# A new instruction order for the middle periods of a fused gated-linear-attention and mixture-of-experts block

### Which function is being tuned?

```python
def attention(x, ...):
    xn = rmsnorm(x, ln1_w)
    q = xn @ Wq;  k = xn @ Wk * scaling;  v = xn @ Wv;  g = xn @ Wg + bg
    gk = log_sigmoid(xn @ Wkg1 @ Wkg2 + bkg2) / NORMALIZER
    def step(S, inp):
        qt, kt, vt, gt = inp
        S = S * exp(gt)[..., None] + kt[..., None] * vt[..., None, :]
        return S, einsum('bhk,bhkd->bhd', qt, S)
    Sf, o = scan(step, S0, (qh, kh, vh, gh))
    o = (o - mu) * rsqrt(var + 1e-05)
    x = x + silu(g) * o @ Wo
    xn2 = rmsnorm(x, ln2_w)
    return x + silu(xn2 @ W1) * (xn2 @ W3) @ W2

def moe(x, ...):
    logits = xf @ gate_w + gate_b
    top_val, top_idx = top_k(logits, 2)
    gate_score = softmax(top_val)
    comb = einsum('tk,tke->et', gate_score, onehot(top_idx)) * alpha[:, None]
    for w1, b1, w2, b2, w in experts:
        acc = acc + (gelu(xf @ w1 + b1) @ w2 + b2) * w[:, None]

x = x + attention(layernorm(x), ...)
x = x + moe(layernorm(x), ...)
```

### What was edited?

VectorE's list is written anew for period 0 and for the periods after it. The key-by-value products are no longer hung on every second scan but stand in the list as pairs. In periods 1 to 3 `head_scale` goes ahead of the statistics of the routed unit (`route_stats`), scan 11 ahead of `place`, scans 12 and 13 and the last pair ahead of MLP block 4, and scans 14 and 15 with the split of the unit after next ahead of block 5. On TensorE `sum_keys(p, 0)` goes ahead of `x3_turn`, the last `sum_keys` one step forward, and `mlp_turn` has two filler matmuls fewer. ScalarE takes `first_norm` ahead of the routed unit's norm. The routing records get two buffers, and their scatter in period 3 begins four columns later. In the expert loop `hand_over` goes ahead of `weigh`.

```diff
@@ -170,8 +170,8 @@
         numbered = s1("numbered", [P, 2, TT, E])
         pos = s1("pos", [P, 2, TT])
         pos_i = s1("pos_i", [P, 3, 2, TT], I32)
-        where = s1("where", [P, 2, TT], I32)
-        record = s1("record", [P, 2, TT, 4], I32)
+        where = s1("where", [P, 2, 2, TT], I32)
+        record = s1("record", [P, 2, 2, TT, 4], I32)
         over = s1("over", [P, E, T // P])
         columns_f = s1("columns_f", [P, E])
         full_f = s1("full_f", [P, E])
@@ -535,7 +535,7 @@
 
                 n = HD * b + d
                 pool.wait_ge(state_ready, n + 1)
-                if b == 0 and d < HD - 2:
+                if d < HD - 2 and (b == 0 or d in (9, 13)):
                     pool.wait_ge(kv_ready, n - d % 2 + 4)
                 if d == 0:
                     pool.wait_ge(q_ready, b + 1)
@@ -551,19 +551,22 @@
                     pool.wait_ge(record_ready, b + 1)
                     pool.wait_ge(filled, 16)
                 nc.gpsimd.indirect_dma_start(
-                    out=table_dram, out_offset=bass.IndirectOffsetOnAxis(ap=where[:, k, t:t + 1], axis=0),
-                    in_=record[:, k, t, :], in_offset=None).then_inc(recorded, 16)
-                if j == 2 * UNITS[b] - 1 and b + 1 < U:
-                    pool.wait_ge(recorded, 16 * 2 * T0[b + 1])
-                    pool.sem_inc(record_free, 1)
-
-            pool.sem_inc(record_free, 1)
+                    out=table_dram, out_offset=bass.IndirectOffsetOnAxis(ap=where[:, b % 2, k, t:t + 1], axis=0),
+                    in_=record[:, b % 2, k, t, :], in_offset=None).then_inc(recorded, 16)
+
+            def give_record(written):
+                pool.wait_ge(recorded, 16 * 2 * T0[written])
+                pool.sem_inc(record_free, 1)
+
             for p in range(U):
                 for d in range(HD):
                     query(p, d)
-                    if p >= 3 and d < 2 * UNITS[p - 3]:
-                        write_record(p - 3, d)
+                    if p >= 3 and 4 <= d < 4 + 2 * UNITS[p - 3]:
+                        write_record(p - 3, d - 4)
+            give_record(1)
             for b in range(U - 3, U):
+                if b == U - 1:
+                    give_record(U - 1)
                 for j in range(2 * UNITS[b]):
                     write_record(b, j)
                     if b == U - 1:
@@ -756,7 +759,7 @@
             def mlp_turn(b):
                 if b > 0:
                     pe.wait_ge(x3T_ready, KB * b)
-                keep_busy(up_ps[0][:], 5)
+                keep_busy(up_ps[0][:], 3)
                 for kb in range(KB):
                     if b > 0:
                         pe.wait_ge(logits_read, b)
@@ -862,10 +865,10 @@
                     keys(coming)
                 if head >= 0:
                     out_proj(head)
+                if p < U:
+                    sum_keys(p, 0)
                 if routed >= 0:
                     x3_turn(routed)
-                if p < U:
-                    sum_keys(p, 0)
                 if coming < U:
                     values(coming, 0)
                 if routed >= 0:
@@ -890,10 +893,12 @@
                         sum_keys(p, 2)
                     elif f == 4 and p + 2 < U:
                         zn_turn(p + 2)
+                    elif f == MB and p < U:
+                        keep_busy(up_ps[1][:], 3)
+                        sum_keys(p, 3)
+                        keep_busy(up_ps[1][:], 3)
                     elif f == MB + 1 and p < U:
-                        keep_busy(up_ps[0][:], 5)
-                        sum_keys(p, 3)
-                        keep_busy(up_ps[0][:], 3)
+                        keep_busy(up_ps[0][:], 2)
                         head_var(p)
             pe.wait_ge(hT_used, MB * U)
             keep_busy(ring[0][:], 6)
@@ -1177,15 +1182,13 @@
                     head_norm(head)
                 if coming < U:
                     queries(coming)
+                    gate_abs(coming)
+                    gate_soft(coming)
+                if head >= 0:
+                    first_norm(head)
                 if routed >= 0:
                     route_norm(routed)
-                if coming < U:
-                    gate_abs(coming)
-                    gate_soft(coming)
-                if routed >= 0:
                     route_x3(routed)
-                if head >= 0:
-                    first_norm(head)
                 if coming < U:
                     keys(coming)
                 if p + 2 < U:
@@ -1346,10 +1349,6 @@
                     initial = state(b - 1, d)[:, WIDTH[b - 1] - 1:WIDTH[b - 1]]
                 V.tensor_tensor_scan(state(b, d), decay_ps[:, 0:w], kv[n % 4][:, 0:w], initial, ALU.mult,
                                      ALU.add).then_inc(state_ready, 1)
-                if d % 2 == 1 and d + 1 < HD:
-                    key_value(b, d + 1)
-                    key_value(b, d + 2)
-
             def head_gate(b, m):
                 dve.wait_ge(silu_ready, 2 * b + m + 1)
                 dve.wait_ge(o_squared, 2 * b + m + 1)
@@ -1468,14 +1467,14 @@
                 V.tensor_tensor(scores[:, 3, 0:n], scores[:, 1, 0:n], scores[:, 2, 0:n], ALU.mult).then_inc(route_chain, 1)
                 V.tensor_reduce(pos[:, :, 0:n], numbered[:, :, 0:n], AX.X, ALU.add).then_inc(route_chain, 1)
                 V.tensor_tensor(taken[:], taken[:], taken_t[:], ALU.add).then_inc(route_chain, 1)
-                dve.wait_ge(record_free, b + 1)
+                late(dve, record_free, b - 1)
                 for k in range(2):
-                    V.tensor_copy(record[:, k, 0:n, 0:2],
+                    V.tensor_copy(record[:, b % 2, k, 0:n, 0:2],
                                   token_id[:, bass.ds(T0[b], n)].unsqueeze(2).broadcast_to([P, n, 2])
                                   ).then_inc(route_chain, 1)
                 need(b, 2 * n + 12)
                 V.tensor_copy(pos_i[:, 0, :, 0:n], pos[:, :, 0:n]).then_inc(route_chain, 1)
-                V.tensor_tensor(record[:, :, 0:n, 2].bitcast(F32), scores[:, 2:4, 0:n], scores[:, 4:6, 0:n],
+                V.tensor_tensor(record[:, b % 2, :, 0:n, 2].bitcast(F32), scores[:, 2:4, 0:n], scores[:, 4:6, 0:n],
                                 ALU.mult).then_inc(route_chain, 1)
 
                 need(b, 2 * n + 16)
@@ -1486,7 +1485,7 @@
                 V.scalar_tensor_tensor(pos[:, :, 0:n], pos_i[:, 1, :, 0:n], float(E * COLS), pos_i[:, 2, :, 0:n], ALU.mult,
                                        ALU.add).then_inc(route_chain, 1)
                 need(b, 2 * n + 20)
-                V.tensor_copy(where[:, :, 0:n], pos[:, :, 0:n]).then_inc(record_ready, 1)
+                V.tensor_copy(where[:, b % 2, :, 0:n], pos[:, :, 0:n]).then_inc(record_ready, 1)
 
             def low_part(w, raw, ready):
                 return V.tensor_tensor(w[1][:], raw, w[0][:].bitcast(F32), ALU.subtract).then_inc(ready, 1)
@@ -1539,85 +1538,106 @@
             for p in range(U + 1):
                 head, coming, routed = p - 1, p + 1, p - 2
 
-                def step(d):
+                def step(*columns):
                     if p < U:
-                        scan(p, d)
-
-                if p > 0 and coming < U:
-                    attn_split(coming)
-                if p < U:
-                    key_value(p, 0)
-                    key_value(p, 1)
-                step(0)
+                        for d in columns:
+                            scan(p, d)
+
+                def pair(d):
+                    if p < U:
+                        key_value(p, d)
+                        key_value(p, d + 1)
+
                 if p == 0:
+                    pair(0)
+                    step(0)
                     second_start()
-                step(1)
-                if p == 0:
-                    step(2)
-                    step(3)
+                    step(1)
+                    pair(2)
+                    step(2, 3)
+                    pair(4)
                     attn_split(1)
-                if head >= 0:
-                    head_gate(head, 1)
+                    attn_stats(2)
+                    step(4, 5)
+                    pair(6)
+                    step(6)
+                    decay_log(1)
+                    mean_square(2)
+                    scales(2)
+                    step(7)
+                    pair(8)
+                    step(8, 9)
+                    pair(10)
+                    step(10)
+                    for i, (raw, w) in enumerate([(raw_1, w1), (raw_3, w3)]):
+                        dve.wait_ge(w_mlp_hi, i + 1)
+                        low_part(w, raw[:], w_mlp)
+                    head_gate(0, 0)
+                    step(11)
+                    pair(12)
+                    step(12, 13)
+                    pair(14)
+                    step(14, 15)
+                    attn_split(2)
+                    continue
+
+                pair(0)
+                step(0, 1)
+                pair(2)
+                step(2)
```

(87 more changed lines are left out.)

### What does the profiler show before the change?

The page is one execution under the profiler, slowest core; times in us unless marked ns, Lnnn a source line. Parts: engine busy times, 40 slices in busy tenths (PEclk is TensorE's granted clock), DMA queues, the critical chain, the costliest instruction groups (busy, mean ns, idle before and its releaser), DMA issues.

```text
span 604.8 us, 9700 instructions
## 1 busy us (share of the span) xinstructions
PE 520.8 (86%) x3234; PEld 416.4 (69%) x3234; DVE 368.7 (61%) x671; ACT 288.2 (48%) x526; POOL 279.0 (46%) x248
## 2 busy tenths in 40 slices
PE   8589889998899777988975899999999978898980
PEld 3454357765575555656831599999999978798980
DVE  3699997698789869451541354336535476466351
ACT  4565366238412731175320464538545677476350
POOL 2044633342345554440605523555653576668544
PEclk9889898999898868998985899999999999899996
DMA  7693323224322410050062332334432266435231
GB/s 231 183 282 105 105 70 106 69 71 139 105 71 69 139 37 0 1 184 26 1 203 80 99 134 35 43 53 115 100 52 44 40 179 207 130 107 114 41 48 12
DMA packets 41092, 57.92 MB, mean 96 GB/s; under 512 B 6917, under 2 KB 27418, under 8 KB 40922
## 3 DMA queue, kind: packets, MB, share of 16 engines
q1 hardware_dynamic: 31770, 47.07, 24.5%
q0 software_dynamic: 9280, 10.31, 9.9%
HBM read 46.41 MB, written 12.26 MB: 97 GB/s over the span
## 4 chain that ended last, share of the span: by engine, by line
PE 31%; issue 11%; DMA 6%; POOL 4%; DVE 3%; ACT 1%; DVEq 0%; POOLq 0%; ACTq 0%
DMA out_dram<-y_out,row_out 5%; PE up_ps L367 3%; PE up_ps L368 2%; PE up_ps L369 2%; PE ring L625 2%; PE ring L367 2%; PE ring L369 2%; PE ring L368 2%; PE res_ps L369 2%; PE res_ps L368 2%; PE res_ps L367 2%; POOL routing_table L553 2%; PE mix_ps L369 2%; PE mix_ps L367 2%; PE mix_ps L368 2%
## 5 line engine op out<-in xcount | busy, mean ns | idle before, releaser
L545 POOL TENSOR_TENSOR qs<-state_all,q_sb 128x512 f32<-128x512 f32 x64 | 90.2, 1417 | 149.6 <-DVE state_all L1347 103.7
L592 POOL DMA_INDIRECT out_dram<-y_out,row_out x42 | 84.7, 2016 | 74.3 <-DVE y_out L1693 61.5
L1347 DVE TENSOR_TENSOR_SCAN state_all<-mix_ps,kv 128x512 f32<-128x512 f32 x64 | 76.7, 1208 | 0.1
L1256 ACT CAST hidT<-hid 128x1024 fp32r<-128x1024 f32 x42 | 42.1, 1052 | 68.2 <-PE res_ps L369 62.7
L1333 DVE TENSOR_TENSOR kv<-vrep,k_sb 128x512 f32<-128x512 f32 x64 | 65.6, 1063 | 4.2 <-DMA vrep<-v_rows 4.2
L579 POOL DMA_INDIRECT landing<-normed_rows,row_in x46 | 48.0, 1043 | 24.5 <-POOL row_in L576 16.2
L553 POOL DMA_INDIRECT routing_table<-record,where x32 | 36.2, 1131 | 47.0 <-DVE where L1489 39.1
L1678 DVE TENSOR_TENSOR hidT<-hid,hidT 128x1024 fp32r<-128x1024 f32 x42 | 49.6, 1221 | 12.7 <-ACT hidT L1256 12.7
L367 PE MATMUL up_ps<-xT,ew 128*128 128x256 f32 x168 | 47.8, 284 | 8.7 <-DVE xT L1664 7.1
L367 PE MATMUL ring<-ew,hidT 128*128 128x256 f32 x168 | 50.1, 298 | 2.7 <-DVE hidT L1678 2.7
L368 PE MATMUL ring<-ew,hidT 128*128 128x256 f32 x168 | 48.1, 287 | 0.0
(11 more groups left out here) (237 smaller groups left out, 1383.8 us busy)
## 6 DMA issues: line engine op xcount, KB each, us to landing
vrep<-v_rows SPq DMA_DIRECT2D x64, 256.0 KB, 3.4
raw_e<-in_L_ffn_fc_w_dram SPq DMA_DIRECT2D x16, 1024.0 KB, 5.7
xin<-in_L_attn_x_dram SPq DMA_DIRECT2D x4, 512.0 KB, 5.6
v_rows<-vT SPq DMA_DIRECT2D x8, 256.0 KB, 2.1
out_dram<-x SPq DMA_DIRECT2D x4, 512.0 KB, 3.0
normed_rows<-x SPq DMA_DIRECT2D x4, 512.0 KB, 3.4
b_bc<-in_L_ffn_fc_b_dram SPq DMA_DIRECT2D x1, 1024.0 KB, 6.0
landing<-normed_rows,row_in POOLq DMA_INDIRECT x46, 3.5
```

Source lines behind the costliest of these rows:

```text
L545: nc.gpsimd.tensor_tensor(qs[d % QS][:, 0:w], state(b, d), q_sb[b % 2][:, 0:w], ALU.mult).then_inc(qs_ready, 1)
L592: nc.gpsimd.indirect_dma_start(out=out_rows, out_offset=bass.IndirectOffsetOnAxis(ap=row_out[:, h:h + 1], axis=0), in_=y_out[:, h, :], in_ ...
L1256: nc.scalar.copy(hidT[0][:, fs, :], hid[:, fs, :]).then_inc(hid_hi, 1)
L1347: V.tensor_tensor_scan(state(b, d), decay_ps[:, 0:w], kv[n % 4][:, 0:w], initial, ALU.mult, ALU.add).then_inc(state_ready, 1)
```

### What were the times without the change?

| | before |
|---|---|
| median of 3 runs | 611.45 us (608.43 to 614.26) |
| profiled execution, its own time | 606.5 us |
| span of the profiled execution | 604.8 us |
| busy: PE, DVE, ACT, POOL | 520.8, 368.7, 288.2, 279.0 us |
| scans of the columns (L1347) | 64, 76.7 us, mean 1208 ns |
| products key by value (L1333) | 64, 65.6 us, mean 1063 ns |
| products by the query on POOL (L545) | 64, 90.2 us, mean 1417 ns |

### Faster or slower?

The kernel now needs 3.1% less time.

| | before | after |
|---|---|---|
| median | 612.86 us (608.43 to 614.81, 4 runs) | 592.94 us (590.74 to 595.80, 4 runs) |
| ratio | | 0.9688, 95% interval 0.9617 to 0.9758 |
| profiled execution, its own time | 606.5 us | 590.74 us |
| span | 604.8 us | 589.0 us |
| busy: PE, DVE, ACT, POOL | 520.8, 368.7, 288.2, 279.0 us | 512.2, 357.9, 288.8, 270.9 us |

The change made the kernel 3.1% faster. The periods gained about twice the 12 us that were forecast, and a part was given back behind them.

What follows compares the result with a forecast made beforehand. The prediction took TensorE and VectorE as limits in turn in periods 1 to 3, with TensorE's 21.1 us idle capping the gain. Its sum was 611.45 - 12 + 1.5, about 601 us, range 592 to 611.

Steps and rivals of the forecast that it cites:

- the 12 us that were forecast: Periods 1 to 3: gain of 2.5, 4 and 5.5 us out of TensorE's idle time, 12 us in sum.
- work put ahead of MLP block 4 fills a wait, and the last scan ends sooner: Periods 1 to 3, VectorE: two scans and a product pair, about 4.5 us, fill the wait; last scan some 3 us earlier.
- This cap: Periods 1 to 3: TensorE's idle time, 2.8, 6.7 and 11.6 us, 21.1 us in all, limits the gain.
- the clock as an aside: Period 3: part of the gain may come as granted clock, 0.84 there against 0.97; no separate size.
- no work to speak of is removed: Periods 1 to 3: the change removes hardly any work; no time counted for it.
- head_scale ahead of the routed unit's statistics: Periods, VectorE: head_scale no longer waits for the statistics, 1.4 us and the aggregates behind them, which shortens the chain.
- 1.5 us of loss: Expert loop: the 0.42 us copy ahead of weighing delays GpSimd's adds when rows have not landed; 1.5 us lost.
- its strongest rival: Expert loop: landing to fetch becomes one ring, 0.5 to 1 us for each of 22 tiles, about 618 us; chance 0.11.

### Why was the forecast right in direction and mechanism, and too small in the periods?

The kernel went from 612.86 to 592.94 us, ratio 0.9688 (0.9617 to 0.9758). The main cause is VectorE's new list in periods 1 to 3: put alone, with GpSimd's two waits, into the kernel before, it takes the stretch of these periods from 181.89 to 159.88 us, 22.0 of the 25.0 us that the whole change gains there (156.86 us). Timed, that kernel has a ratio of 0.9751, about 2.5 of the 3.1%. The forecast of 601 us (592 to 611) named the list and had the direction; the measured median keeps the range by 0.9 us. That it does is in part luck: the gain in the periods was 13 us larger than forecast, and the loss behind them about 8 us larger in the traces.

**Right: work put ahead of MLP block 4 fills a wait, and the last scan ends sooner.** The forecast counted two scans and a pair of products, about 4.5 us. One of the two scans stood ahead of block 4 already; one scan and the pair were added, 2.7 us in period 2 of the changed kernel. VectorE's waits for the MLP products of these periods fell from 24.3 to 9.5 us, the one ahead of block 4 in period 2 from 3.70 to 0.95. With only the last scans put back behind blocks 4 and 5 the stretch grew by 10.3 us. The time comes out behind the MLP phase, not in it: from the product of the last block to the next head_scale 38.56 us against 28.91 over three periods, where the chain of key sums, head norm and projection hangs on the last scan. Over half of that excess, 5.35 us, lies in period 2, at a granted clock of 0.68 in place of 1.00.

**Mis-sized: the gain in the periods, 12 us forecast, 25.0 measured.** The forecast took TensorE's time outside its busy time, 21.1 us, as a cap and granted a bit over half of it: 2.5, 4 and 5.5 us for periods 1, 2 and 3, which gained 7.0, 9.0 and 9.0. This cap is the step that failed. In fact that time fell by 14.8 us, to 6.3, and TensorE's busy time fell as well, from 160.79 to 150.56 us. Some of that is filler: `keep_busy` fell from 14.57 to 12.34 us there. The granted clock rose from 0.92 to 0.97, and at the lower of its levels the same matmuls take longer, so busy time was no fixed floor. Two of the MLP's matmuls of one form in period 3 of the changed kernel, before and after the clock rose from 1.2 to 2.4 GHz:

```profile
202.55 0.63 PE L367 MATMUL up_ps<-zn2T,w 128*128 128x512 f32 x1
...
203.67 0.39 PE L367 MATMUL up_ps<-zn2T,w 128*128 128x512 f32 x1
```

The forecast had named the clock as an aside and given it no term. By section, 8.6 us came between head_scale and MLP block 0, 10.9 us between blocks 0 and 5, and 4.6 us behind block 5, 24.0 us from head_scale to head_scale.

**Missed: where the products key by value stand.** The forecast said that no work to speak of is removed, and so had no term for them. VectorE's products fell from 65.6 to 50.8 us, with the same 64 instructions: a pair takes 1.28 us alone and 2.34 beside GpSimd's multiply, and the new list puts pairs behind other work, not right behind a scan. With the products hung on every second scan again the stretch grew by 8.5 us and the section from head_scale to block 0 by 9.3. How much of this is the doubled time and how much the mere order, ahead of first_sum and the MLP's split, was not parted. With only GpSimd's two new waits taken out, VectorE's busy time grew by 6.2 us and the stretch by 1.0 in the trace, as most of it fell into waits for TensorE; yet the timed ratio was 0.9794 in place of 0.9688, some 6 us of the whole, so what those pairs cost stays open.

**Over-rated: head_scale ahead of the routed unit's statistics.** The forecast counted it as one of two things that shorten the chain. With the statistics first again the periods grew by 0.9 us, little more than two executions of the same periods differ by (0.4 us). In the period behind the scans this order seems even to cost, as the statistics could fill VectorE's wait for the head norm there: from the last scan to the next logits it took 15.79 us before, 19.92 after, and 17.50 with the statistics first. That the period behind the scans could lose, 4.0 us from the last scan to the first copy of landed rows, was nowhere in the sum. With VectorE's list alone it lost 8.6 us, at a granted clock of 0.78 in place of 0.82, and from the last scan to the next logits it took 21.86 us; so this list brings the loss, and another part of the change takes 4.6 us of it back.

**Right as a mechanism, too small: the expert loop.** The forecast counted 1.5 us of loss and gave as its strongest rival a ring of landing, copy, weighing, adds and fetch. The ring is there: copies waited for landings 37.5 us in 13 waits against 11.3 us in 6, and the stretch from the first copy to the end grew by 5.9 us. What is clear of scatter lies at the end, where the last copy's wait of 5.16 us holds back a weighing and the adds: from the first matmul of the last tile to the end it took 30.3 us before, 34.5 after, and 30.3 with the old order put back in the changed kernel. The rival's price, 0.5 to 1 us a tile over 22 tiles, was too high, as in most tiles the longer waits for landings fell where VectorE had time: 26 us more of them made the piece from the first to the last copy 2.4 us longer; and by the rival's own terms it would have ended at 616 to 627 us, where the forecast named 618.

So the sum that the trace gives is -0.7 - 25.0 + 4.0 + 5.9 = -15.8 us, against -12 + 1.5 in the forecast. The timed medians differ by 19.9 us; the 4 us between the two figures are not in the traces.

The Trainium skill, page "SBUF — State Buffer", section "Who interferes with whom", says that a VectorE instruction with two SBUF inputs contends with a GpSimd instruction that reads SBUF, and that the loser of this exclusive lock waits. The traces agree: the products (two SBUF inputs) take 1.28 or 2.34 us a pair, while the scans beside them, which read one input from PSUM, stay at 1.21 us whether GpSimd runs or not.

### What carries over to other kernels?

Cut a period at the work that opens and closes its critical chain, and ask of each instruction of a fixed list in which section it stands: VectorE work put ahead of what opens the chain lengthened it here, 8.5 us for products moved there, while a scan and a pair put ahead of a wait of 3.70 us took 2.75 us off it. Put long independent work ahead of a known wait, and the work that opens the next chain first of all. Before putting one wait ahead of another in a loop, follow what hangs on the second: if it leads back to the first, a slack transfer has become part of a ring, and one late landing holds back the next fetch. Look at the last turn above all, since nothing behind it can hide the wait: here it cost 4.2 us.

### What did the runs show of the hardware that was not expected?

An instruction list with the same VectorE instructions took 11.5 us less of VectorE's busy time in the periods (150.72 to 139.19 us), and with only the products put back behind the scans, most of them beside GpSimd's multiplies, it returned to 150.63 us. With the last scans late, the stretch behind block 5 of period 2 ran at a granted clock of 0.68, a mix of its levels of 1.2 and 2.4 GHz, and took 15.83 us, where the changed kernel ran it at 1.00 in 10.48 us. TensorE had waited 2.52 us for GpSimd right before the clock fell; that this wait brought the fall is not shown.
